# A four-head feed-forward on pairs of token tiles: 128-partition block-diagonal weights instead of 64-partition ones

## The diff under test

Two token tiles are packed side by side on the 128 partitions: three 128-wide transposes replace six 64-wide ones, `FXT` and `HXT` have 384 columns instead of 768, and `F1`, `F2` and the gate weights hold their 64-row block twice on the diagonal. The first bias becomes the `bias` operand of ScalarE's ReLU. The second bias is split once, in the setup, into three bf16 parts on three rows, and added by one product of three rows with ones, broadcast over the tiles. Clears of the unused rows go away, two pairs of slots become single slots (50 and 52 for 49, 50 and 52, 55; 77 for 76, 77), and `SPLIT0_AT`, where the split of the row maxima starts, goes from slot 55 to 50.

```diff
@@ -57,7 +57,7 @@
 W1, W1_COLS = columns((("wt", KCHUNKS * E), ("tokb", 1)))
 W2, W2_COLS = columns((("wkq", 2 * E), ("wvt", P), ("wout", E), ("bv", P), ("bout", E), ("centre", P), ("bkq", 2),
                        ("hl", E + 1), ("bq", HEADS * E), ("bkv", 2 * E), ("mask", P)))
-W3, W3_COLS = columns((("sel", HEADS * SELC), ("f1", 2 * E), ("f2", E), ("fgw", HEADS), ("gb", HEADS * EXPERTS),
+W3, W3_COLS = columns((("sel", HEADS * SELC), ("f1", 2 * E), ("f1b", 1), ("f2", 2 * E), ("f2b", E), ("fgw", 2 * HEADS), ("gb", HEADS * EXPERTS),
                        ("lng", E), ("lnb", E), ("fng", E), ("fnb", E), ("hlt", E)))
 
 
...
@@ -89,7 +89,7 @@
     hl = np.concatenate([w["L0_ffn_hl_w"].reshape(E, E), w["L0_ffn_hl_b"].reshape(E, 1)], 1)
     bq = np.zeros((HEADS, D, HEADS, EXPERTS, D), np.float32)
     bkv = np.zeros((HEADS, D, 2, HEADS, D), np.float32)
-    f1 = np.zeros((HEADS, D, 2 * HEADS, D), np.float32)
+    f1 = np.zeros((HEADS, D, HEADS, D), np.float32)
     f2 = np.zeros((HEADS, D, HEADS, D), np.float32)
     sel = np.zeros((EXPERTS, 32, HEADS, SELC), np.float32)
     for n in heads:
...
@@ -109,12 +109,13 @@
         ("hl", 0, hl), ("bq", 0, bq.reshape(E, HEADS * E)), ("bkv", 0, bkv.reshape(E, 2 * E)), ("mask", 0, mask)))
     rep = lambda a: np.repeat(np.asarray(a).reshape(1, -1), P, 0)
     each = lambda name: rep(np.tile(w[name], HEADS))
-    b1 = np.zeros((1, 2 * E), np.float32)
-    b1[0, 0:E] = np.tile(w["L0_ffn_fc1_b"], HEADS)
+    both = lambda name, block: ((name, 0, np.concatenate([block, np.zeros_like(block)], 1)),
+                                (name, E, np.concatenate([np.zeros_like(block), block], 1)))
     w3 = packed(W3, W3_COLS, (
-        ("sel", 0, sel.reshape(P, HEADS * SELC)), ("f1", 0, f1.reshape(E, 2 * E)), ("f1", E, b1),
-        ("f2", 0, f2.reshape(E, E)), ("f2", E, np.tile(w["L0_ffn_fc2_b"], HEADS)[None, :]),
-        ("fgw", 0, w["L0_ffn_fgate_w"].T), ("gb", 0, rep(w["L0_ffn_gate_b"])),
+        ("sel", 0, sel.reshape(P, HEADS * SELC)), *both("f1", f1.reshape(E, E)),
+        ("f1b", 0, twice(np.tile(w["L0_ffn_fc1_b"], HEADS)[:, None], 0)), *both("f2", f2.reshape(E, E)),
+        ("f2b", 0, np.tile(w["L0_ffn_fc2_b"], HEADS)[None, :].repeat(3, 0)),
+        *both("fgw", w["L0_ffn_fgate_w"].T), ("gb", 0, rep(w["L0_ffn_gate_b"])),
         ("lng", 0, each("L0_ffn_ln_g")), ("lnb", 0, each("L0_ffn_ln_b")),
         ("fng", 0, each("L0_ffn_fnorm_g")), ("fnb", 0, each("L0_ffn_fnorm_b")), ("hlt", 0, hl.T)))
     return {"x": x, "txt": txt, "w1": w1, "w2": w2, "w3": w3, "ident": np.eye(P, dtype=np.float32)}
...
@@ -213,7 +214,11 @@
         WK = sb("WK", [P, 2 * E])
         HLD = WK[0:E + 1, E:2 * E]
         WV = sb("WV", [P, HEADS, 32])
-        F1, F2, FGW = part3("f1"), part3("f2"), part3("fgw")
+        F1, F1B, F2, F2B, FGW = part3("f1"), part3("f1b"), part3("f2"), part3("f2b")[0:3, :], part3("fgw")
+        F2P = sb("F2P", [3, 3, E], BF16)
+        F2R = sb("F2R", [3, 2, E])
+        F2S = sb("F2S", [3, E], BF16)
+        ONES = sb("ONES", [3, P], BF16)
         SEL = part3("sel").rearrange("p (n c) -> p n c", n=HEADS)
         R = sb("R", [P, HEADS, TILES, D])
         GB = part3("gb").rearrange("p (n e) -> p n e", n=HEADS)
...
@@ -267,8 +272,8 @@
         FX = sb("FX", [P, TILES, HEADS, D])
         FO = sb("FO", [P, TILES, HEADS, D])
         OUT = sb("OUT", [P, TILES, E])
-        FXT = sb("FXT", [P, PADDED])
-        HXT = sb("HXT", [P, PADDED])
+        FXT = sb("FXT", [P, PADDED // 2])
+        HXT = sb("HXT", [P, PADDED // 2])
         S4 = sb("S4", [P, 6, HEADS * TILES, EXPERTS])
 
 
...
@@ -378,11 +383,11 @@
         PROJ_AT = (22, 31, 38, 45, 65, 74)
         V_AT, TURN_AT, RESID_AT = (3, 7), (16, 19), 20
         DEN_AT, MIX_AT, Y_AT = 17, 31, 35
-        FX_AT, FC1_AT, FC2_AT, Z_AT = (49, 50), (52, 55), 60, 63
-        FO_AT, FG_AT = (76, 77), 82
+        FX_AT, FC1_AT, FC2_AT, Z_AT = 50, 52, 60, 63
+        FO_AT, FG_AT = 77, 82
         MAX0_AT, MAX1_AT = 67, 9
-        SPLIT0_AT, SPLIT1_AT = 55, 6
-        CLEARS, WIDE_CLEARS, FIRST_CLEARS = 15, 2, 6
+        SPLIT0_AT, SPLIT1_AT = 50, 6
+        CLEARS, WIDE_CLEARS, FIRST_CLEARS = 11, 2, 6
 
         def known_first_heads(b):
 
...
@@ -495,7 +500,7 @@
 
             clears = [(XFT[0][E:P, :], 0.0), (XFT[0][E:E + 1, :], 1.0), (XFT[1][E:P, :], 0.0), (XFT[1][E:E + 1, :], 1.0), (NM[:, :, :], 0.0),
                       (MT[0][:, :, :], 1), (MT[1][:, :, :], 1), (zero_rows(0), 0.0), (zero_rows(1), 0.0), (KA[1][KDIM:P, :, :], 1.0),
-                      (OT[:, :], 1.0), (FXT[E:P, :], 0.0), (FXT[E:E + 1, :], 1.0), (HXT[E:P, :], 0.0), (HXT[E:E + 1, :], 1.0)]
+                      (OT[:, :], 1.0)]
             assert len(clears) == CLEARS
 
             def clear(first, end):
...
@@ -742,22 +747,16 @@
                                 done(act, f"{name}_centred", b + 1)
                                 act.activation(AS[:, :, :].rearrange("p t (n d) -> p (t n) d", n=HEADS), YC[:, :, :], ACT.Square
                                                ).then_inc(S(f"{name}_squared"), 1)
-                        for c, at in enumerate(FX_AT):
-                            if slot == at + OUT_LAG:
-                                lo, hi = halves(PADDED)[c]
-                                act.wait_ge(S("fxt_psum"), 2 * b + c + 1)
-                                act.copy(FXT[0:E, lo:hi], PS[0:E, 7, 0:hi - lo]).then_inc(S("fxt"), 1)
-                        for c, at in enumerate(FC1_AT):
-                            if slot == at + RELU_LAG:
-                                lo, hi = halves(PADDED)[c]
-                                act.wait_ge(S("fc1_psum"), 2 * b + c + 1)
-                                at_least(act, "fc2_psum", b)
-                                act.activation(HXT[0:E, lo:hi], PS[0:E, MISC, 0:hi - lo], ACT.Relu).then_inc(S("fc1_relu"), 1)
-                        for c, at in enumerate(FO_AT):
-                            if slot == at + OUT_LAG:
-                                lo, hi = halves(PADDED)[c]
-                                act.wait_ge(S("fot_psum"), 2 * b + c + 1)
-                                act.copy(FOT[:, lo:hi], PS[0:E, 7, 0:hi - lo]).then_inc(S("fot"), 1)
+                        if slot == FX_AT + OUT_LAG:
+                            act.wait_ge(S("fxt_psum"), b + 1)
+                            act.copy(FXT[:, :], PS[:, MISC, 0:PADDED // 2]).then_inc(S("fxt"), 1)
+                        if slot == FC1_AT + RELU_LAG:
+                            act.wait_ge(S("fc1_psum"), b + 1)
+                            at_least(act, "fc2_psum", b)
+                            act.activation(HXT[:, :], PS[:, MISC, 0:PADDED // 2], ACT.Relu, bias=F1B).then_inc(S("fc1_relu"), 1)
+                        if slot == FO_AT + OUT_LAG:
+                            act.wait_ge(S("fot_psum"), b + 1)
+                            act.copy(FOT, PS[:, MISC, 0:PADDED // 2]).then_inc(S("fot"), 1)
                         if slot == FG_AT + 2:
                             done(act, "fg_sub", b + 1)
                             act.activation(FE, FL, ACT.Exp).then_inc(S("fg_exp"), 1)
...
@@ -975,12 +974,9 @@
                             dve.wait_ge(S("resid"), HEADS)
                             stage(dve.tensor_tensor(Y[:, :, :], Y[:, :, :], R[:, :, :, :].rearrange("p n t d -> p (n t) d"), ALU.add), "y_in")
                         inner_norm("y", b, slot, Y_AT, Y[:, :, :], 6, LNG, LNB, FX[:, :, :, :].rearrange("p t n d -> p n t d"))
-                        for c, at in enumerate(FC1_AT):
-                            if slot == at + RELU_LAG + 1:
-                                lo, hi = halves(PADDED)[c]
-                                dve.wait_ge(S("fc1_relu"), 2 * b + c + 1)
-                                stage(dve.scalar_tensor_tensor(HXT[0:E, lo:hi], FXT[0:E, lo:hi], 0.0, HXT[0:E, lo:hi],
-                                                               ALU.not_equal, ALU.mult), "hxt")
+                        if slot == FC1_AT + RELU_LAG + 1:
+                            dve.wait_ge(S("fc1_relu"), b + 1)
+                            stage(dve.scalar_tensor_tensor(HXT[:, :], FXT[:, :], 0.0, HXT[:, :], ALU.not_equal, ALU.mult), "hxt")
                         if slot == FC2_AT + 1:
                             dve.wait_ge(S("fc2_psum"), b + 1)
                             stage(dve.scalar_tensor_tensor(Y[:, :, :].rearrange("p k d -> p (k d)"), FX[:, :, :, :].rearrange("p t n d -> p (t n d)"), 0.0,
...
@@ -1042,6 +1038,20 @@
                 dve.tensor_copy(IDB[:, :], IDENT).then_inc(S("w_main"), 1)
                 dve.tensor_copy(MASKB[:, :], part2("mask")).then_inc(S("w_main"), 1)
                 dve.wait_ge(S("w3_in"), 16)
+                dve.memset(ONES[:, :], 1.0).then_inc(S("bias_parts"), 1)
+                dve.tensor_copy(F2P[:, 0, :], F2B).then_inc(S("bias_parts"), 1)
+                dve.wait_ge(S("bias_parts"), 2)
```

(74 more changed lines are left out.)

## The computation

```python
sx = einsum('bsh,ndh->bnsd', x, hl_w) + hl_b            # 4 heads of 16
q, k, v = ...                                           # q for 4 experts each
att = softmax(einsum('bnesd,bntd->bnest', q, k) * d**0.5 + causal)
qkv = einsum('bnest,bntd->bnesd', att, v)
...
hn = layernorm(mixed + resid, ln_g, ln_b)
fx = transpose(hn, (0, 2, 1, 3)).reshape(b, s, nh, d)
pm = fx == 0
hx = where(pm, 0, fx @ fc1_w.T + fc1_b)
hx = relu(hx)
hx = where(pm, 0, hx @ fc2_w.T + fc2_b)
hx = layernorm(hx + fx, fnorm_g, fnorm_b)
fout = hx.reshape(b, s, h)
fg = softmax(fout @ fgate_w.T, axis=-1)
out = fout.reshape(b, s, nh, d) * fg[..., None]
```

## Where the time went without the edit

| | before |
|---|---|
| time, median of 3 (lowest to highest) | 1520.86 us (1520.43 to 1522.56) |
| the profiled execution's own time | 1519.96 us |
| its span | 1517.9 us |
| TensorE matmul busy | 1365.9 us (90%) |
| TensorE weight load busy (overlaps) | 826.1 us (54%) |
| VectorE busy | 1211.3 us (80%) |
| ScalarE busy | 940.6 us (62%) |
| GpSimd busy | 755.4 us (50%) |
| chain that ended last | TensorE 68%, VectorE 18%, ScalarE 7%, issue 4% |

### Profiler output for the unedited kernel

One profiled execution on the slowest core, in us unless ns is written; L12 is line 12 of the kernel. 1 busy time (PEld: TensorE's weight loads), 2 busy tenths in 40 slices (PEclk: granted clock), 3 DMA queues, 4 the chain that ended last, 5 costly groups with the idle time before them and its releaser, 6 DMA issues.

```text
span 1517.9 us, 32886 instructions
## 1 busy us (share of the span) xinstructions
PE 1365.9 (90%) x12410; PEld 826.1 (54%) x12474; DVE 1211.3 (80%) x2383; ACT 940.6 (62%) x2071; POOL 755.4 (50%) x972
## 2 busy tenths in 40 slices
PE   6997689999999999999999999999999999999743
PEld 4886345555555655555555555555555555545322
DVE  6674797788989898989898988888888889786332
ACT  3453147666666666766676667676767666666730
POOL 4543223355656554555546464645465656443442
PEclk9998899999999999999999999999999999999985
DMA  7201562323231323223333323332333231310000
GB/s 250 82 22 20 57 79 38 44 37 47 27 48 27 47 28 47 39 38 48 38 48 39 48 38 48 38 48 37 49 37 49 30 46 28 47 22 8 1 6 5
DMA packets 59636, 65.82 MB, mean 43 GB/s; under 512 B 20312, under 2 KB 58200, under 8 KB 58456
## 3 DMA queue, kind: packets, MB, share of 16 engines
q1 hardware_dynamic: 59048, 62.59, 27.9%
q10 hardware_dynamic: 432, 1.13, 0.2%
HBM read 13.31 MB, written 2.90 MB: 11 GB/s over the span
## 4 chain that ended last, share of the span: by engine, by line
PE 68%; DVE 18%; ACT 7%; issue 4%; POOL 2%; DMA 1%; SPq 0%; ACTq 0%; POOLq 0%; DVEq 0%
PE PS L1204 16%; PE PS L1166 14%; PE PS L1181 12%; DVE NM L853 9%; PE PS L1216 4%; PE PS L1184 3%; ACT PT L664 3%; PE PS L1234 3%; PE PS L1287 2%; PE PS L1311 2%; PE PS L1295 2%; PE PS L1316 1%; PE PS L1329 1%; PE PS L1340 1%; DVE NP L853 1%
## 5 line engine op out<-in xcount | busy, mean ns | idle before, releaser
L664 ACT ACTIVATE PT<-PS 128x392 f32<-128x392 f32 (+3 forms) x1408 | 683.5, 521 | 224.0 <-PE PS L1166 215.4
L853 DVE TENSOR_REDUCE NM<-PS 128x1 f32<-128x452 f32 (+4 forms) x1216 | 681.6, 586 | 114.7 <-PE PS L1181 64.1
L1181 PE MATMUL PS<-KA,QA 125*128 125x452 bf16 (+5 forms) x2048 | 485.3, 288 | 40.3 <-DVE NM L853 15.6
L1166 PE MATMUL PS<-QA,KA 128*128 128x392 bf16 (+3 forms) x1344 | 458.9, 344 | 38.5 <-ACT PT L664 37.7
L514 POOL TENSOR_SCALAR_AFFINE_SELECT PT<-PT 128x512 f32<-128x512 f32 (+1 forms) x384 | 255.4, 675 | 280.7 <-ACT PT L664 276.7
L1204 PE MATMUL PS<-PT,VA 128*32 128x196 f32 (+4 forms) x5120 | 305.0, 365 | 0.6 <-POOL PT L514 0.6
L1181 PEld LDWEIGHTS PS<-KA,QA 125*128 125x128 bf16 (+1 forms) x2048 | 186.4, 100 | 147.7 <-DVE NM L853 50.9
L1166 PEld LDWEIGHTS PS<-QA,KA 128*128 128x128 bf16 (+1 forms) x1408 | 143.4, 103 | 206.2 <-ACT PT L664 113.9
L1184 PE MATMUL PS<-MASKB,IDB 128*128 128x128 bf16 (+3 forms) x896 | 224.9, 251 | 0.0
L1204 PEld LDWEIGHTS PS<-PT,VA 128*32 128x32 f32 x5120 | 137.1, 109 | 148.4 <-issue 123.5
L597 POOL TENSOR_TENSOR S<-S,NEG_HALF 128x24 f32<-128x24 f32 x32 | 137.2, 4288 | 2.7
(11 more groups left out here) (196 smaller groups left out, 1562.9 us busy)
## 6 DMA issues: line engine op xcount, KB each, us to landing
QA<-Q SPq DMA_DIRECT2D x192, 177.0 KB, 6.4
X<-in_x SPq DMA_DIRECT2D x8, 1176.0 KB, 6.4
KA<-K SPq DMA_DIRECT2D x128, 44.2 KB, 6.7
KA<-K2B SPq DMA_DIRECT2D x64, 44.2 KB, 6.9
MT<-MK SPq DMA_DIRECT2D x64, 44.2 KB, 4.3
out<-OUT SPq DMA_DIRECT2D x16, 160.0 KB
H<-in_txt SPq DMA_DIRECT2D x8, 256.0 KB, 7.3
QA<-NT SPq DMA_DIRECT2D x32, 33.2 KB
```

Of the source, the lines that this page charges most:

```text
L664: act.activation(PT[j][0:r, e0:e0 + ne, lo - j * P:lo - j * P + w], PS[0:r, ring_bank(S_BANKS, p, slot), 0:ne * w].rearrange("p (e w) -> p ...
L853: dve.tensor_reduce(dst, PS[0:r, ring_bank(M_BANKS, 1 - p, slot), 0:ne * w].rearrange("p (e w) -> p e w", e=ne), AX.X, ALU.max, negate=Tru ...
L1166: pe.matmul(PS[0:r, ring_bank(S_BANKS, p, slot), 0:ne * w], KA[p][:, n, j * P:j * P + r], QA[p][:, h0:h0 + ne, lo:lo + w], start=True, sto ...
L1181: mm = pe.matmul(bank[:, e * w:(e + 1) * w], QA[q][0:P - MROWS, n * EXPERTS + e0 + e, s0:s0 + r], KA[q][0:P - MROWS, n, lo:lo + w], start= ...
```

## On the chip

The kernel now needs 2.8% less time.

The changed kernel takes 1478.18 us (median of 4, 1477.06 to 1478.75) against 1521.0 us: a ratio of 0.9718, 95% interval 0.9706 to 0.973, 42.8 us less. The profiled execution took 1478.75 us with a span of 1476.9 us; the span before was 1517.9 us.

A forecast was written before the change was run, and what follows sets the result against it. TensorE, busy 381 of 400 us in the middle stretch, was taken as the bound. 51 us less work plus 10 us of waits made at most 61 us; three quarters, 46 us, with 1 to 2 us setup cost, gave 1476 us (1460 to 1498).

The forecast's parts named there:

- TensorE sets the pace of the slots: Middle stretch: TensorE is busiest, 381 of 400 us, and ScalarE's exponentials mostly wait for it, so less TensorE work shortens slots.
- Twice the output width in half the instructions is nearly half the time: TensorE's transposes, products and gate logits: short products cost 253 ns at 4 and 280 at 64 columns; about 55 us less.
- The bias product: Three-row product on TensorE that adds the second bias: comes back 16 times at roughly 280 ns, 4.5 us more.
- 51 us less work on TensorE: TensorE: about 55 us saved by halving instruction counts, less 4.5 us for the three-row bias product.
- the five groups: TensorE's two sets of transposes, first product, second product and gate logits, 110.2 us together, to be halved in number.
- The waits for copies between the halves of the transposes: TensorE's waits for ScalarE's copy, 5.3 us for each set of transposes, would go: together about 10 us.
- Neither sits on the path by itself: ScalarE's 15.5 and 15.1 us groups and one VectorE group of 17.6 us halve; off the path, but both help.
- the sum: Upper bound of the gain, 61 us: 51 us less TensorE work and about 10 us of waits for copies.
- A quarter of the gain lost to VectorE and the two-bank hand-off: VectorE, 88% busy, and the two-bank hand-off with ScalarE catch some freed slots: about three quarters of 61 us remain, 46 us.
- Setup: Before the pipeline: preparing the second bias would cost 1 to 2 us.

## Afterwards

### Why the prediction was right in its number and wrong in one of its reasons

The forecast was 1476 us (1460 to 1498), and the kernel took 1478.2 us instead of 1521.0 us: 42.8 us less.

- **TensorE sets the pace of the slots, and its halved instruction count is the main gain: right.** The main cause of the 43 us is that the transposes and float32 products of the feed-forward are half as many, on an engine that is busy for 383 of 400 us in the middle stretch. With only these issued twice again, and all else as changed, the kernel took 1517.4 us: 39 of the 43 us went. TensorE's busy time rose by 39.8 us with it and the span by 39.0 us.
- **Twice the output width in half the instructions is nearly half the time: right.** The transposes, the first product and the logits halved (from 85.6 to 43.8 us). In the second layer an instruction with 128 output columns took 275 ns at the median, as one with 64 did, and both start 112 ns apart.
- **The bias product, forecast at 280 ns an iteration, 4.5 us: too cheap.** It took 340 ns, starts later behind the work ahead of it, and delays what follows. By the start times of the slots it costs 0.51 us an iteration, about 8 us. So the second layer, forecast to fall from 24.6 to 16.8 us, stood at 21.1 us by its rows.
- **51 us less work on TensorE: the mis-sized term, measured 35.1 us.** The forecast added up the busy times of rows. By rows 45.3 us went. But each row includes time in which its instructions overlap with the next ones: where no other product ran beside them, the five groups took 79.9 us before and 42.0 us after, and TensorE's busy time as a whole fell from 1365.9 to 1330.8 us.
- **The waits for copies between the halves of the transposes, 10 us: gone, as forecast.** The idle time put down to them, 5.3 us for each set, is absent after the change. Outside the setup TensorE's idle time fell by 9.8 us in all.
- **"Neither sits on the path by itself" (ScalarE and VectorE, for their halved instructions): wrong.** With only the three evictions and the zeroing split into two instructions of the old size, TensorE's work unchanged, the kernel took 1494.5 us, 16 us more. Their busy times in the middle stretch (276 and 351 of 400 us) had been taken for slack. But TensorE waits for each eviction before its next use of the shared PSUM bank (0.32 us before a first product), and the exponentials that free the score banks stand behind it on ScalarE. This is no separate gain that the sum left out: TensorE's idle time rose by 11.1 us in that run, about what the forecast had counted as waits for copies. Which of the three evictions and the zeroing pays was not tried.
- **One put-back hiding behind the other: no.** With TensorE's work repeated and the evictions split the kernel took 1535.9 us, 58 us more than the changed one, where the two alone give 39 + 16 = 55 us. That is 15 us above the old kernel. About 8 us of it are the bias product, 2 us the setup; the rest is open, since the evictions stand in one slot where the old kernel had them in two.
- **A quarter of the gain lost to VectorE and the two-bank hand-off, 15 us: the size came out, the reason did not.** What was missing from the sum was for the most part never there: 51 us of rows against 35.1 us of the engine. That a discount given for another reason took away nearly the same 16 us is luck. 35.1 us less busy and 9.8 us less idle, with 3.9 us more idle in the setup, are the 41.0 us of the span. A loss of the forecast kind exists, but is small: some iterations take about 0.6 us longer, 3 to 4 us in all by an estimate from the lengths of the iterations. In these a VectorE subtraction takes 0.77 instead of 0.51 us beside GpSimd's work, and TensorE then waits 0.23 us for a maxima bank. Without VectorE's zeroing instruction the time from the first to the last exponential was the same as with it (1209.4 against 1209.9 us), and GpSimd's split of the maxima moved back to its old slot left the long iterations as they were. What makes only some iterations long stays open.
- **Setup, forecast at 1 to 2 us: 3.9 us in the profiled execution.** Without the seven small VectorE instructions the first exponential came at 211.7 us, as in the old kernel; with them at 213.4 to 215.5 us. So about 1.7 us is the chain, and up to 2.1 us came and went together with stretches at the lower granted clock.

The Trainium skill, Perfetto Trace Analysis, section Identifying the Most-Contended Engine, says that the busy share of matmuls is a poor measure of how close TensorE is to its limit, since they are pipelined. This case agrees: the share in the middle stretch went from 381 to 383 of 400 us while the kernel became 2.8% faster.

The Trainium skill, TensorE: Matmul & The Clock Gate, section LDWEIGHTS, says that a weight load goes by its columns and not by its rows. The trace agrees nearly: the load of 3 rows and 128 columns took 91 ns, those of 128 rows and 128 columns, also bf16, 102 ns.

### What to carry to other kernels

Where one engine is busy all the time with many short instructions, filling its partitions and halving its count pays nearly in full. But take the saving from what the engine's busy time is as a whole, or from the distance between starts, and not from a sum of rows that overlap, and put every helper product in the sum with what it delays. An engine that is busy for only 70% can still be on the path when others wait for each of its results in turn; look at who waits for an eviction, and what stands behind it in its queue, before calling it slack. And when a forecast comes out right, put back the parts one at a time and then together: the sum may be right through two errors, as here through a saving that was too large and a discount that had another cause.

### What the runs showed of the hardware

- A product of 3 contraction rows with 384 columns (bf16) took 331 ns at the median, as long as the score products with 128 rows and 384 columns, 0.33 us in the timeline. Few rows saved nothing.
- Float32 product instructions (two for each product) started 112 ns apart with 4, 8, 64 and 128 columns, and about 323 ns apart with 384. Those with 64 and with 128 columns took 275 ns each at the median. The first one behind the three-row bf16 product took 377 ns, and the next started 213 ns after it.
- A row's busy time overlaps with its neighbours'. Repeated work that added 39.8 us to TensorE's busy time as a whole added about 50 us by rows, and 39.0 us to the span.
- On ScalarE a ReLU on 64 partitions and 384 columns took 484 ns without and 575 ns with a per-partition bias operand; the same with 128 partitions took 581 ns.
